# Last down set of a fused attention and feed-forward layer: inverse square root in steps between additions, both halves of six rows normalised on ScalarE, stores in that order

## What was changed

Three things change in the last down set and behind it. `newton` is split into its seed and its step. For rows 0, 4, 1, 5 and for rows 2, 6 the aggregation and the seed now come after the second product of the following p, and one Newton step each after its fourth, fifth and sixth product; rows 3, 7 keep the old form. ScalarE normalises both halves of the first six row tiles of the order (0, 4, 1, 5, 2, 6), and VectorE only the second halves of 3 and 7. SyncE waits for and issues the stores in that order.

```diff
@@ -36,6 +36,7 @@
 ROW_ORDER = (4, 5, 6, 7, 0, 1, 2, 3)
 TAIL_ROWS = (0, 4, 1, 5, 2, 6, 3, 7)
 TAIL_STAT = (0, 4, 6)
+TAIL_ACT = 6
 
 SEM_NAMES = (
     ["d_wkv%d" % j for j in range(4)] + ["d_wo%d" % j for j in range(4)]
@@ -512,10 +513,15 @@
             e.wait_ge(S["d_out3"], 32)
             r_load(1, 3)
             for i, tt in enumerate(TAIL_ROWS):
-                e.wait_ge(S["s_yn"], 16 + i + 1)
-                y_store(1, tt, 0)
-                e.wait_ge(S["s_yl"], i + 1)
-                y_store(1, tt, 1)
+                if i < TAIL_ACT:
+                    for dcp in range(2):
+                        e.wait_ge(S["s_yn"], 16 + 2 * i + dcp + 1)
+                        y_store(1, tt, dcp)
+                else:
+                    e.wait_ge(S["s_yl"], i - TAIL_ACT + 1)
+                    y_store(1, tt, 1)
+                    e.wait_ge(S["s_yn"], 16 + TAIL_ACT + i + 1)
+                    y_store(1, tt, 0)
             for tt in range(8):
                 e.wait_ge(S["d_out%d" % tt], 64)
 
@@ -850,14 +856,16 @@
                 if i in TAIL_STAT:
                     e.wait_ge(S["s_rst2"], 3 + TAIL_STAT.index(i))
                 normalize(tt, 0)
+                if i < TAIL_ACT:
+                    normalize(tt, 1)
 
         @block.vector
         def _(e):
             e.memset(AP(VB, 128, [[32 * VST, 128], [VST, 32], [1, 1]]), 1.0).then_inc(S["s_ones"], 1)
             nw = [0]
 
-            def newton(var, y, n):
-                ve, ti, t = NVE[:, 0:n], NTI[:, 0:n], NTT[:, 0:n]
+            def newton_seed(var, y, n):
+                ve, ti = NVE[:, 0:n], NTI[:, 0:n]
                 e.tensor_scalar(ve, var, EPS, None, ALU.add).then_inc(S["s_nw"], 1)
                 nw[0] += 1
                 e.wait_ge(S["s_nw"], nw[0])
@@ -868,18 +876,25 @@
                 e.tensor_scalar(y.bitcast(I32), ti, -1.0, MAGIC, ALU.mult, ALU.add
                                 ).then_inc(S["s_nw"], 1)
                 nw[0] += 1
+
+            def newton_step(y, n):
+                ve, t = NVE[:, 0:n], NTT[:, 0:n]
+                e.wait_ge(S["s_nw"], nw[0])
+                e.tensor_tensor(t, y, y, ALU.mult).then_inc(S["s_nw"], 1)
+                nw[0] += 1
+                e.wait_ge(S["s_nw"], nw[0])
+                e.scalar_tensor_tensor(t, t, -0.5, ve, ALU.mult, ALU.mult
+                                       ).then_inc(S["s_nw"], 1)
+                nw[0] += 1
+                e.wait_ge(S["s_nw"], nw[0])
+                e.scalar_tensor_tensor(y, t, 1.5, y, ALU.add, ALU.mult
+                                       ).then_inc(S["s_nw"], 1)
+                nw[0] += 1
+
+            def newton(var, y, n):
+                newton_seed(var, y, n)
                 for _ in range(3):
-                    e.wait_ge(S["s_nw"], nw[0])
-                    e.tensor_tensor(t, y, y, ALU.mult).then_inc(S["s_nw"], 1)
-                    nw[0] += 1
-                    e.wait_ge(S["s_nw"], nw[0])
-                    e.scalar_tensor_tensor(t, t, -0.5, ve, ALU.mult, ALU.mult
-                                           ).then_inc(S["s_nw"], 1)
-                    nw[0] += 1
-                    e.wait_ge(S["s_nw"], nw[0])
-                    e.scalar_tensor_tensor(y, t, 1.5, y, ALU.add, ALU.mult
-                                           ).then_inc(S["s_nw"], 1)
-                    nw[0] += 1
+                    newton_step(y, n)
                 e.wait_ge(S["s_nw"], nw[0])
 
             def prep(hu):
@@ -1111,25 +1126,44 @@
                 e.bn_stats(BN2[:, o:o + 6], rt(n2, tt, half)).then_inc(S["s_bn2"], 1)
                 nb[0] += 1
 
-            def rows_stat(blk, rows, done):
-                rows = list(rows)
+            def stat_ap(t, w, o, rows):
+                c0 = col(rows[0])
+                return AP(t, w * c0 + o, [[8 * w, 128], [w * (col(rows[1]) - c0), len(rows)]])
+
+            def stat_aggr(blk, rows, done):
                 e.wait_ge(S["s_bn2"], nb[0])
                 for tt in rows:
                     c = col(tt)
                     e.bn_aggr(MV2[:, 2 * c:2 * c + 2], BN2[:, tt * 24:(tt + 1) * 24]
                               ).then_inc(S["s_ag2"], 1)
                 e.wait_ge(S["s_ag2"], blk * 8 + done)
-                t0, n = col(rows[0]), len(rows)
-                st = col(rows[1]) - t0
-
-                def v(t, w, o):
-                    return AP(t, w * t0 + o, [[8 * w, 128], [w * st, n]])
-
                 e.wait_ge(S["s_rst2"], nr[0])
-                newton(v(MV2, 2, 1), v(RS2, 1, 0), n)
-                e.scalar_tensor_tensor(v(NM2, 1, 0), v(MV2, 2, 0), -1.0, v(RS2, 1, 0),
-                                       ALU.mult, ALU.mult).then_inc(S["s_rst2"], 1)
+
+            def stat_end(rows):
+                e.wait_ge(S["s_nw"], nw[0])
+                e.scalar_tensor_tensor(stat_ap(NM2, 1, 0, rows), stat_ap(MV2, 2, 0, rows), -1.0,
+                                       stat_ap(RS2, 1, 0, rows), ALU.mult, ALU.mult
+                                       ).then_inc(S["s_rst2"], 1)
                 nr[0] += 1
+
+            def rows_stat(blk, rows, done):
+                rows = list(rows)
+                stat_aggr(blk, rows, done)
+                newton(stat_ap(MV2, 2, 1, rows), stat_ap(RS2, 1, 0, rows), len(rows))
+                stat_end(rows)
+
+            def tail_stat(p, n):
+                rows = ((), (), (0, 4, 1, 5), (2, 6))[p]
+                if not rows:
+                    return
+                var, rs = stat_ap(MV2, 2, 1, rows), stat_ap(RS2, 1, 0, rows)
+                if n == 1:
+                    stat_aggr(1, rows, 4 if p == 2 else 6)
+                    newton_seed(var, rs, len(rows))
+                elif n in (3, 4, 5):
+                    newton_step(rs, len(rows))
+                    if n == 5:
+                        stat_end(rows)
 
             def dn_set(qq, dcp):
                 n2 = qq * 2 + dcp
@@ -1190,8 +1224,10 @@
                                 wsum(qq + 1, 0, p)
                     if n2 == 7 and m == 1 and p == 3:
                         rows_stat(0, range(4, 8), 4)
-                    if n2 == 15 and m == 7 and p >= 1:
-                        rows_stat(1, ((0, 4, 1, 5), (2, 6), (3, 7))[p - 1], (4, 6, 8)[p - 1])
+                    if n2 == 15:
+                        tail_stat(p, mi)
+                    if n2 == 15 and m == 7 and p == 3:
+                        rows_stat(1, (3, 7), 8)
                     if p < 3 or n2 == 15:
                         continue
                     if m == 5:
@@ -1210,8 +1246,8 @@
                     gu_pair(qq, j)
                 for dcp in range(2):
                     dn_set(qq, dcp)
-            for i, tt in enumerate(TAIL_ROWS):
-                e.wait_ge(S["s_rst2"], 2 + sum(i >= k for k in TAIL_STAT))
+            e.wait_ge(S["s_rst2"], 2 + len(TAIL_STAT))
+            for tt in TAIL_ROWS[TAIL_ACT:]:
                 e.tensor_scalar(rrow(tt, 1), rrow(tt, 1), MV2[:, 2 * col(tt):2 * col(tt) + 1],
                                 RS2[:, col(tt):col(tt) + 1], ALU.subtract, ALU.mult).then_inc(S["s_yl"], 1)
 
```

## The computation

```python
def _layernorm(x, axis=-1, eps=1e-5):
    m = jnp.mean(x, axis=axis, keepdims=True)
    v = jnp.var(x, axis=axis, keepdims=True)
    return (x - m) / jnp.sqrt(v + eps)

def _L0_ffn_ref(x, w_gate, w_up, w_down):
    gate = jnp.einsum('bsd,hd->bsh', x, w_gate)
    up = jnp.einsum('bsd,hd->bsh', x, w_up)
    gated = jax.nn.silu(gate) * up
    return jnp.einsum('bsh,dh->bsd', gated, w_down)

x = _layernorm(x + _L0_attn_ref(x, ...), axis=-1)
x = _layernorm(x + _L0_ffn_ref(x, w_gate, w_up, w_down), axis=-1)
```

## Baseline

| | |
|---|---|
| time, median of 3 runs (lowest to highest) | 4141.85 us (4057.28 to 4145.66) |
| time of the profiled execution | 3852.33 us |
| span of the profiled execution, slowest core | 3850.7 us (the eight cores: 3830.1 to 3850.7) |
| granted TensorE clock, mean of a core | 0.992 to 0.994 |
| busy over the span | TensorE 97%, VectorE 55%, ScalarE 34% |
| statistics of rows 0, 4, 1, 5 on VectorE, after p = 1 | 3783.80 to 3788.07 us |
| statistics of rows 2, 6, after p = 2 | 3802.43 to 3806.44 us |
| statistics of rows 3, 7, after p = 3 | 3820.12 to 3824.01 us |
| the fifteen stores after the first one | issued from 3824.89 to 3837.5 us |
| share of the 16 DMA engines, 3802 to 3824 us | 0.00 |

### One profiled run, no edit

One profiled execution on the slowest core, in us unless ns is written; L12 is line 12 of the kernel. 1 busy time (PEld: TensorE's weight loads), 2 busy tenths in 40 slices (PEclk: granted clock), 3 DMA queues, 4 the chain that ended last, 5 costly groups with the idle time before them and its releaser, 6 DMA issues.

```text
span 3850.7 us, 63810 instructions; the slowest of 8 cores (3830.1 to 3850.7 us)
## 1 busy us (share of the span) xinstructions
PE 3749.5 (97%) x23680; PEld 1962.2 (51%) x23680; DVE 2103.0 (55%) x3327; ACT 1297.8 (34%) x1434; POOL 304.6 (8%) x535
## 2 busy tenths in 40 slices
PE   7999999999999999999999999999999999999995
PEld 3456666666666654444444444444444444444442
DVE  1123323333333356776675676687676676676675
ACT  0039989999999941101101101101200100100100
POOL 1001100000000000000000000000000000000000
PEclk9999999999999999999999999999999999999997
DMA  9625574455455349775555555577954555554462
GB/s 159 102 68 158 132 184 144 136 161 153 135 162 154 97 117 200 151 202 88 87 147 93 88 148 93 88 214 158 200 142 97 88 138 103 87 138 101 86 174 88
DMA packets 166587, 506.41 MB, mean 132 GB/s; under 512 B 80144, under 2 KB 80144, under 8 KB 134672
## 3 DMA queue, kind: packets, MB, share of 16 engines
q0 software_dynamic: 78512, 395.35, 46.0%
q1 hardware_dynamic: 87776, 106.98, 9.7%
HBM read 596.64 MB, written 91.23 MB: 179 GB/s over the span
## 4 chain that ended last, share of the span: by engine, by line
PE 90%; DMA 4%; DVE 3%; issue 1%; SPq 1%; ACT 0%; POOL 0%; DVEq 0%; another core or an unknown queue 0%; POOLq 0%; ACTq 0%
PE stB L690 14%; PE oa L690 13%; PE stA L690 11%; PE oa L573 9%; PE stA L623 6%; PE stB L623 6%; PE stA L701 4%; PE stB L701 4%; PE wop L610 4%; PE oa L701 4%; PE oy L583 3%; PE stB L557 2%; PE oy L701 2%; PE wop L701 2%; PE stA L557 2%; PE wop L594 1%
## 5 line engine op out<-in xcount | busy, mean ns | idle before, releaser
L573 PEld LDWEIGHTS oa<-VB,PX 128*128 128x128 bf16 x6144 | 433.1, 98 | 242.6 <-issue 2.0
L813 ACT ACTIVATE PX<-stA 128x1024 bf16<-128x1024 f32 x512 | 524.2, 1024 | 51.1 <-PE stA L623 21.1
L813 ACT ACTIVATE PX<-stB 128x1024 bf16<-128x1024 f32 x512 | 524.0, 1023 | 49.9 <-PE stB L623 22.2
L828 ACT ACTIVATE PX<-stA 128x512 f32<-128x512 f32 x64 | 38.2, 597 | 1455.2 <-PE stA L690 1455.2
L573 PE MATMUL oa<-VB,PX 128*128 128x129 bf16 x6144 | 516.2, 220 | 0.2 <-ACT PX L813 0.2
L623 PE MATMUL stA<-QHY,KB 128*128 128x512 bf16 x1024 | 305.4, 380 | 3.3 <-ACT PX L813 2.1
L623 PE MATMUL stB<-QHY,KB 128*128 128x512 bf16 x1024 | 305.0, 379 | 0.1
L610 PE MATMUL wop<-WB,QHY 128*128 128x512 bf16 x768 | 282.4, 380 | 6.7 <-DVE PX L954 5.1
L583 PE MATMUL oy<-VB,PX 128*128 128x129 bf16 x2048 | 262.6, 220 | 0.0
L358 POOL DMA_DIRECT2D PX<-wgu_h x256 | 135.5, 530 | 1537.4 <-DVE PX L910 582.0
L690 PE MATMUL stB<-PR,PX 128*128 128x512 bf16 x1024 | 241.9, 379 | 4.0 <-DVE PX L1037 4.0
(11 more groups left out here) (245 smaller groups left out, 5080.0 us busy)
## 6 DMA issues: line engine op xcount, KB each, us to landing
PX<-wgu_h POOLq DMA_DIRECT2D x256, 512.0 KB, 5.7
PX<-wsd_hbm POOLq DMA_DIRECT2D x76, 1024.0 KB, 5.8
PR<-wp_h POOLq DMA_DIRECT2D x64, 1024.0 KB, 7.9
wsd_hbm<-PR POOLq DMA_DIRECT2D x64, 640.0 KB, 5.0
PX<-wpd_h POOLq DMA_DIRECT2D x32, 1024.0 KB, 9.3
PX<-xn_h SPq DMA_DIRECT2D x14, 1024.0 KB, 9.6
y1f_hbm<-PX SPq DMA_DIRECT2D x14, 1024.0 KB, 5.3
QHY<-y1f_hbm SPq DMA_DIRECT2D x24, 512.0 KB, 16.1
```

The lines of the kernel that those rows point to most:

```text
L573: mm = e.matmul(oa2[idx % 2][:, g * 130: g * 130 + 129], ex(gp, sub * 512 + g * 128, sub * 512 + (g + 1) * 128), vn_ap(t), start=(t == 0 a ...
L813: e.activation(ex(gp, 0, 1024), st2[p % 2][:, :], AF.Exp, scale=SCALE).then_inc(S["s_exp"], 1)
```

## Measured

New time over old: 0.994, so faster.

The changed kernel is faster by 0.6%: the ratio to the kernel before is 0.994, with a 95% interval of 0.9927 to 0.9954. The median of seven runs is 3833.92 us (3828.3 to 4564.16) against 3958.78 us for the kernel before (3851.18 to 4145.66, seven runs on record in all). In some executions of either kernel the cores of a die show a lower granted clock and the time is some per cent longer; the ratio leaves these out, and without them the kernel before takes 3851 to 3858 us (three of its seven runs) and the changed one 3828 to 3835 us (five of its seven). The profiled execution of the changed kernel took 3834.7 us (before: 3852.33 us).

A forecast was written before the change was run, and what follows sets the result against it. Bounds: TensorE's waits for VectorE in the last down set, then 26 us of stores with nothing else working. 9 us from the set plus 16 us from the stores: 4141.85 - 25 = 4117 us, 0.6% less; range 4030 to 4138 us.

The forecast's parts named there:

- gain of 25 us: Whole span: ends near 3826 us in place of 3850.7, 9 us from the last down set and 16 us from the stores.
- The waits of TensorE: Last down set, first additions of p = 2 and 3: 4.4 and 3.8 us, each expected to shrink to 1 or 2 us.
- The set, 9 us: Last down set: with statistics moved between additions, the last statistics end about 9 us sooner, near 3815 us.
- 14 us of VectorE work for each p against TensorE's 12: Last down set: 4 us of statistics plus 14 operations of 0.7 us on VectorE per p, TensorE 12 us.
- The stores, 16 us: Behind the set: twelve of sixteen stores leave earlier; four remain, 2.1 MB, about 7 us plus some 3 us; saves 16 us.
- The way to the other side: p = 2 and 3: inserted steps hold back additions, clock stays at half, 24 us of matmuls take 48; time 4142 us.

## Looking back

### Why the prediction was right in its main mechanism and wrong in its number

The last down set works through four steps, p = 0 to 3, each with two row tiles of the output. The main cause of the outcome is that twelve of the sixteen last stores are now issued before the last scale is ready (the inverse square root of rows 3, 7), eight of them while the last down set is still computed. Before, fifteen of them stood in turn behind second halves that VectorE normalised after everything else, and the end came 23.9 us after the last scale; now it comes after 10.3 us. With the normalising and the order of the stores changed alone, the kernel gained 16.0 us of the 21.8 us (ratio 0.9948, 0.9933 to 0.9964), while both waits of TensorE for VectorE (4.4 and 3.8 us) stood at full length. The second cause is the moved statistics: alone they gained 5.9 us (0.9977, 0.9965 to 0.9988). These lengths are medians of the eight cores, counted from the last row statistics of p = 1.

**The number.** The prediction took its gain of 25 us from the median of the three times given, 4141.85 us, and forecast 4117 us, with 4030 to 4138 us as the range. The median measured was 3833.92 us. The step that failed is the starting value: the profiled execution of the same kernel took 3852.33 us, 290 us less than that median, and three of the four later runs of the kernel before took 3851 to 3858 us. 3852 - 25 gives 3827 us, and five of the seven runs of the changed kernel took 3828 to 3835 us. The forecast of "0.6% less" is what was measured, but partly by luck: 25 us are 0.6% of the wrong starting value, and the gain was 21.8 us in the traces and about 23 us in the runs. Where the profiled execution and the timed runs disagree by 7%, the range has to reach down to the former.

**The waits of TensorE.** The prediction said that each wait for VectorE (4.4 and 3.8 us) costs about 2.5 us more by the clock, and that both shrink to 1 or 2 us. They shrank further: four waits of 0.2 to 0.4 us are left, 1.1 us together. The cost of the clock was there, though smaller than 2.5 us each: after the two waits the next eight matmuls took 3.4 and 3.3 us to the next start in place of 1.73 us, and the eight behind them 2.4 and 1.8 us, which makes 2.3 and 1.7 us. The slowest ran at the lower of the two levels, and in the changed kernel the clock stays at 1.00 through p = 2. The Trainium skill, "TensorE: Matmul & The Clock Gate", Part 1, gives two levels of the gate, 1.2 GHz for an idle array and 2.4 GHz for a busy one. The traces agree: eight matmuls in 3.4 us against 1.73 us is about two to one, and the granted clock is 0.50 in the last 11.7 us, without matmuls.

**The set, 9 us.** It was 8.3 us: the last row statistics end 27.3 us after those of p = 1, in place of 35.6 us. The matmuls of p = 2 and p = 3 at full clock are 24.2 us, so the waits and the slow clock had cost 11.4 us. Of these 3.1 us are given back, since VectorE, with 4 us of statistics added to some 10 us of additions and row statistics, now sets the pace (13.9 us for p = 2 and 13.4 us for p = 3) and not TensorE (12.1 us for each). The prediction's 14 us of VectorE work for each p against TensorE's 12 was right.

**What the prediction passed over: the steps.** It gave the gain to moving the statistics between additions, and feared that each step holds back an addition. The steps are what makes the move pay. With the whole chain in one piece after the second product of the next p, the last row statistics ended at 33.9 us and 6.7 of the 8.3 us were lost again: TensorE waited 3.2 and 2.9 us for the addition of the fourth product, which stood behind the chain. A chain of 4 us is longer than what TensorE had left to do there; a step of 0.8 us is not, and the waits that it leaves are 0.4 us at most. The whole chain was tried in no other place, so whether a better one exists stays open.

**The stores, 16 us.** The prediction expected four stores to remain behind the last scale, 7 us at 300 GB/s and 3 us around them. Behind the last scale 10.3 us were measured (median), which matches, but it is made up differently: the agreement is luck. Four stores with nothing queued before them take 7.8 us, at 269 GB/s, as the kernel with only the normalising and the stores changed shows. In the changed kernel 2.8 to 3.3 MB go out behind the last scale and not 2.1 MB, because the stores of rows 2 and 6 are not done: the moved statistics shorten the time between their scale and the last one from 17.6 us to 6.0 us. With these four stores left out the end came after 8.0 us; with the chain in one piece, which leaves them 13.9 us, also after 8.0 us; with the eight early stores left out in their stead after 10.0 us.

That queue does not make the 2.5 us alone; the neighbouring core, which writes at the same time, has to be added. On the three cores of the changed kernel whose neighbour had finished its stores, or all but finished, the end came after 8.5 to 8.6 us, on the five others after 10.1 to 11.7 us; with the early stores left out, 7.8 and 8.2 us against 9.4 to 11.3 us. With the stores of rows 2 and 6 left out, three cores whose neighbour was storing (its DMA engines 0.65 to 0.72 busy) still ended after 8.1 to 8.6 us. So the queue or the neighbour alone cost under 1 us, and both together up to 3.9 us; so 8.3 us in the set are worth 5.8 us at the end. The gain behind the last scale was 13.6 us by the medians, not 16 us: the prediction read the core whose end was the longest (26.7 us, where the median of the eight was 23.9 us), and its neighbour stored at the same time.

**The way to the other side** that was named (the clock at half through p = 2 and p = 3) did not come about. It has a real core, as the chain in one piece shows: two waits of about 3 us, and a slow group of matmuls behind each.

### What to carry to other kernels

At the end of a kernel, look for output that is finished and whose store waits in turn behind a slower part of the same loop: here that was worth 16 of 22 us, and an engine that was idle could prepare it. A serial chain of small operations on the engine that feeds TensorE is best cut into pieces shorter than the matmuls already released, since placed whole it only moved the wait here, and the waits of 2.9 to 4.4 us brought 1.3 to 2.3 us of slow clock with them. And a stage shortened ahead of a transfer gives part of its gain back, where the transfer used the time that was cut: here 2.5 of 8.3 us. When cores share a memory, compare the ends of single cores only with a look at what the neighbour moves at that time.

### What the runs showed that I had not expected

The rate of the last stores differs from core to core and from one moment to the next at full DMA share. In the changed kernel, the windows of core 0, which ends at 3815.2 us, and of core 1, from 3810 to 3820 us:

```profile
core 0: us, PE busy (x) PEld busy (x) DVE busy (x) ACT busy (x) POOL busy (x), PEclk, DMA share, GB/s
...
3810.00:3815.00 5.00, 0.00 (x0) 0.00 (x0) 0.00 (x0) 0.00 (x0) 0.00 (x0) 0.50 0.71 220
3815.00:3820.00 5.00, 0.00 (x0) 0.00 (x0) 0.00 (x0) 0.00 (x0) 0.00 (x0) 0.77 0.00 0
core 1: us, PE busy (x) PEld busy (x) DVE busy (x) ACT busy (x) POOL busy (x), PEclk, DMA share, GB/s
...
3810.00:3815.00 5.00, 0.00 (x0) 0.00 (x0) 3.29 (x17) 3.65 (x5) 0.00 (x0) 0.61 0.96 307
3815.00:3820.00 5.00, 0.00 (x0) 0.00 (x0) 1.32 (x2) 2.14 (x2) 0.00 (x0) 0.50 1.02 418
```

Core 1 goes from 307 to 418 GB/s when core 0 has finished. The pairs are 0 and 1, 2 and 3, 4 and 5, 6 and 7; paired in any other way, the two rates below differ by some 32 GB/s at most, and so paired by 75. In the traces of the two kernels and of the five experiments, cut into pieces of 1 us from 3764 us on, a core with its DMA engines at 0.95 or more moved 327 GB/s in the mean where its neighbour was at 0.95 or more too (480 pieces), and 402 GB/s where the neighbour was at 0.05 or less (442 pieces). (Each core's time is counted from its own start; that the steps line up within 1 us says that the two starts do, too.) The Trainium skill, "HBM Reference", Specifications (TRN2), says that two cores share the bandwidth of one memory domain, some 358 GB/s for each when both stream, and that one alone measures about 425. The traces agree with the sharing and nearly with the single core; for two cores that store at once they have 327 GB/s, and there the measurement decides. No run moved the two cores of a pair on purpose, so this is read from how they happened to fall.

It also answers most of a question that the medians left: why the end comes 26.3 us after the last scale with the statistics alone moved, and 23.9 us in the kernel before, with the same fifteen stores behind it. In the kernel before, the last scales of the four pairs lie 0.7, 8.5, 12.8 and 12.9 us apart, and the ends come after 25.8 and 26.7, 24.6 and 25.9, 22.4 and 23.2, 22.5 and 22.6 us. With the statistics alone moved they lie 3.1, 4.5, 8.6 and 8.8 us apart, and the ends come after 26.8 and 27.2, 26.5 and 26.6, 24.8 and 26.0, 25.5 and 25.9 us. The pairs simply lay closer together in that execution. So the 5.9 us of the statistics alone hold some 2 us of chance, and that 5.9 and 16.0 us add up to the 21.8 us of the whole is in part luck.
